# Three VectorE gate factors moved ahead of the first scans, with the sigmoid kept unhalved in a third column

## The edit

`tf` gets a third column. The sigmoid is no longer halved by doubling its divisor: column 2 holds the sigmoid itself, and a further instruction puts 0.5 + 0.5 * sigmoid into column 0. The scale factors read column 2, with factors 0.2 in place of 0.4. The two decay instructions become plain products and wait for the third count of `tf_ready`. `output_scales` moves from behind the first two scans to ahead of `decays`. In `thresholds`, the second threshold is the first one negated and waits for it, where it was made from the PSUM bank again.

```diff
-        tf = sb("tf", [P, 2, NB])
+        tf = sb("tf", [P, 3, NB])
...
-                dve.tensor_scalar(tf[:, 1], tf[:, 1], 1.0, 2.0, ALU.add, ALU.mult).then_inc(tf_ready, 1)
+                dve.tensor_scalar(tf[:, 1], tf[:, 1], 1.0, None, ALU.add).then_inc(tf_ready, 1)
                 dve.wait_ge(tf_ready, 1)
-                dve.reciprocal(tf[:, 0], tf[:, 1]).then_inc(tf_ready, 1)
+                dve.reciprocal(tf[:, 2], tf[:, 1]).then_inc(tf_ready, 1)
+                dve.wait_ge(tf_ready, 2)
+                dve.tensor_scalar(tf[:, 0], tf[:, 2], 0.5, 0.5, ALU.mult, ALU.add).then_inc(tf_ready, 1)
...
-                dve.tensor_scalar(out_scale[:, :], tf[:, 0], 0.4, 0.8, ALU.mult, ALU.add).then_inc(scale_ready, 1)
+                dve.tensor_scalar(out_scale[:, :], tf[:, 2], 0.2, 0.8, ALU.mult, ALU.add).then_inc(scale_ready, 1)
...
             def decays():
-                dve.wait_ge(tf_ready, 2)
+                dve.wait_ge(tf_ready, 3)
                 dve.wait_ge(edecay_ready, 2)
...
-                dve.scalar_tensor_tensor(decay[:, :, :], tf_cols, 0.5, edecay_cols, ALU.add, ALU.mult).then_inc(decay_ready, 1)
+                dve.tensor_tensor(decay[:, :, :], edecay_cols, tf_cols, ALU.mult).then_inc(decay_ready, 1)
...
-                dve.tensor_scalar(thr[:, 1], bank[TOTAL_BANK][:, 0:2], -1.0 / (DFF * C), 0.7, ALU.mult, ALU.mult).then_inc(thr_ready, 1)
+                dve.wait_ge(thr_ready, 1)
+                dve.tensor_scalar(thr[:, 1], thr[:, 0], -1.0, None, ALU.mult).then_inc(thr_ready, 1)
...
             clip_first_keys(dve, 0)
             input_gates()
+            output_scales()
             decays()
             forward_chunk(0, 0, DEN, 0)
             forward_chunk(0, 0, DEN, 1)
-            output_scales()
             clip_keys(dve, 1)
```

More of the change, by code:

```diff
@@ L725, in input_gates @@
                 dve.wait_ge(cond_exped, 1)
-                dve.tensor_scalar(tf[:, 1], tf[:, 1], 1.0, 2.0, ALU.add, ALU.mult).then_inc(tf_ready, 1)
+                dve.tensor_scalar(tf[:, 1], tf[:, 1], 1.0, None, ALU.add).then_inc(tf_ready, 1)
                 dve.wait_ge(tf_ready, 1)
-                dve.reciprocal(tf[:, 0], tf[:, 1]).then_inc(tf_ready, 1)
+                dve.reciprocal(tf[:, 2], tf[:, 1]).then_inc(tf_ready, 1)
+                dve.wait_ge(tf_ready, 2)
+                dve.tensor_scalar(tf[:, 0], tf[:, 2], 0.5, 0.5, ALU.mult, ALU.add).then_inc(tf_ready, 1)
             def output_scales():
                 dve.wait_ge(tf_ready, 2)
-                dve.tensor_scalar(out_scale[:, :], tf[:, 0], 0.4, 0.8, ALU.mult, ALU.add).then_inc(scale_ready, 1)
-                dve.tensor_scalar(mask_scale[:, :], tf[:, 0], 0.4 * EXTRA_SCALE, 0.8 * EXTRA_SCALE, ALU.mult, ALU.add).then_inc(scale_ready, 1)
-                dve.tensor_scalar(bank[DVE_BANK][:, NEG_AT:NEG_AT + NB], tf[:, 0], -0.4, -0.8, ALU.mult, ALU.add).then_inc(scale_ready, 1)
+                dve.tensor_scalar(out_scale[:, :], tf[:, 2], 0.2, 0.8, ALU.mult, ALU.add).then_inc(scale_ready, 1)
+                dve.tensor_scalar(mask_scale[:, :], tf[:, 2], 0.2 * EXTRA_SCALE, 0.8 * EXTRA_SCALE, ALU.mult, ALU.add).then_inc(scale_ready, 1)
+                dve.tensor_scalar(bank[DVE_BANK][:, NEG_AT:NEG_AT + NB], tf[:, 2], -0.2, -0.8, ALU.mult, ALU.add).then_inc(scale_ready, 1)
             def decays():
-                dve.wait_ge(tf_ready, 2)
+                dve.wait_ge(tf_ready, 3)
                 dve.wait_ge(edecay_ready, 2)
@@ L740, in decays @@
                 tf_cols = tf[:, 0:1, :].broadcast_to([P, LAYERS * NC, NB])
-                dve.scalar_tensor_tensor(bank[DVE_BANK][:, 0:ND].rearrange("p (a b) -> p a b", b=NB), tf_cols, 0.5, edecay_cols, ALU.add, ALU.mult).then_inc(decay_psum, 1)
-                dve.scalar_tensor_tensor(decay[:, :, :], tf_cols, 0.5, edecay_cols, ALU.add, ALU.mult).then_inc(decay_ready, 1)
+                dve.tensor_tensor(bank[DVE_BANK][:, 0:ND].rearrange("p (a b) -> p a b", b=NB), edecay_cols, tf_cols, ALU.mult).then_inc(decay_psum, 1)
+                dve.tensor_tensor(decay[:, :, :], edecay_cols, tf_cols, ALU.mult).then_inc(decay_ready, 1)
             def selection_constants():
```

## What the kernel has to compute

```python
tf = sigmoid(sum(time_emb, axis=-1))
decay = exp(-exp(w)) * (0.5 + 0.5 * tf)
# forward and reverse: a = a * decay + ek * v ;  b = b * decay + ek
num = nf + nb - ek * v + euk * v
den = df + db - ek + euk
base = sigmoid(r) * (num / maximum(den, 1e-8))
out = base * (0.8 + 0.2 * tf)
# layer 0: x = x + routed_expert_ffn(out) ; layer 1: x = x + ternary_gelu_ffn(out)
# ternary weights: sign(w) where |w| >= 0.7 * mean(|w|), else 0
```

## Where the time went without the edit

| | |
|---|---|
| median of 3 runs | 96.22 us (96.18 to 97.87) |
| the profiled execution's own time | 96.18 us |
| its span | 94.3 us |
| TensorE matmul busy | 89.2 us (95%) |
| VectorE busy | 80.5 us (85%) |
| ScalarE busy | 79.6 us (84%) |
| GpSimd busy | 69.1 us (73%) |
| chain that ended last | PE 75%, ACT 10%, DVE 5% |
| granted TensorE clock, mean | 0.999 of full speed |

### Profiler output for the unedited kernel

How to read it: one execution, slowest core, us unless ns; L and a number is a source line. 1 busy time by engine, 2 the same in 40 slices (tenths; PEclk the granted TensorE clock), 3 DMA queues, 4 the chain that set the end, 5 groups by cost and what they waited for, 6 DMA issues and landing times.

```text
span 94.3 us, 1983 instructions
## 1 busy us (share of the span) xinstructions
PE 89.2 (95%) x619; PEld 83.7 (89%) x619; DVE 80.5 (85%) x184; ACT 79.6 (84%) x147; POOL 69.1 (73%) x92
## 2 busy tenths in 40 slices
PE   3799999999999999999999999999999999999980
PEld 3699999999998987988888998988999799999970
DVE  1399999999999999999999999999999996556630
ACT  2746989999999996999799998998999999999200
POOL 5077899999999999999998958799643605465600
PEclk9999999999999999999999999999999999999999
DMA  1899998000000000993000000000000000006033
GB/s 48 299 309 387 417 427 351 0 3 3 0 0 0 0 3 7 189 196 59 0 0 0 3 7 0 0 0 0 0 7 0 0 0 0 0 3 222 7 111 111
DMA packets 3930, 7.48 MB, mean 79 GB/s; under 512 B 464, under 2 KB 2768, under 8 KB 3664
## 3 DMA queue, kind: packets, MB, share of 16 engines
q1 hardware_dynamic: 3344, 6.16, 17.3%
q0 software_dynamic: 288, 1.05, 5.7%
q10 hardware_dynamic: 288, 0.15, 0.5%
HBM read 5.26 MB, written 1.05 MB: 67 GB/s over the span
## 4 chain that ended last, share of the span: by engine, by line
PE 75%; ACT 10%; DVE 5%; issue 3%; DMA 3%; POOL 1%; DVEq 0%; ACTq 0%
PE bank L1005 17%; PE bank L1110 17%; PE bank L1076 11%; PE bank L1137 11%; PE bank L1060 9%; PE bank L1016 3%; DMA vec<-in_vectors_dram 3%; PE bank L1024 2%; PE bank L1047 2%; POOL h_lo L304 1%; ACT L692 1%; ACT L654 1%; ACT L652 1%; DVE hm L881 1%; ACT run L538 1%
## 5 line engine op out<-in xcount | busy, mean ns | idle before, releaser
L779 DVE TENSOR_TENSOR_SCAN run<-bank,kv 128x256 f32<-128x256 f32 x32 | 20.0, 670 | 0.1
L304 POOL TENSOR_TENSOR h_lo<-h,h_hi 128x512 fp32r<-128x512 f32 x9 | 12.0, 1334 | 10.1 <-ACT h_hi L311 8.2
L1005 PE MATMUL bank<-ident 128*128 128x128 f32 x130 | 17.6, 301 | 1.5 <-POOL ident L393 1.5
L1005 PEld LDWEIGHTS bank<-ident 128*128 128x128 f32 x130 | 16.8, 159 | 1.5 <-POOL ident L393 1.5
L1110 PE MATMUL bank<-xin_hi,w1T 128*128 128x256 f32 x64 | 16.1, 291 | 0.1
L1137 PE MATMUL bank<-h_hi,w2T 128*128 128x256 f32 x64 | 15.9, 288 | 0.1
L1110 PE MATMUL bank<-xin_lo,w1T 128*128 128x256 f32 x64 | 15.6, 282 | 0.0
L1137 PE MATMUL bank<-h_lo,w2T 128*128 128x256 f32 x64 | 15.6, 282 | 0.0
L1060 PE MATMUL bank<-num,AT 128*128 128x256 f32 x64 | 15.3, 382 | 0.0
L1076 PE MATMUL bank<-hm,BT 128*128 128x256 f32 x64 | 14.7, 382 | 0.1
L614 ACT ACTIVATE h<-bank,vec 128x256 f32<-128x256 f32 x32 | 13.0, 480 | 1.3 <-PE bank L1110 0.9
(11 more groups left out here) (112 smaller groups left out, 181.4 us busy)
## 6 DMA issues: line engine op xcount, KB each, us to landing
w_nat<-in_w_dram SPq DMA_DIRECT2D x2, 1024.0 KB, 8.3
x_nat<-in_x_dram SPq DMA_DIRECT2D x4, 256.0 KB, 5.0
w_sign<-w_below POOLq DMA_DIRECT2D x2, 512.0 KB, 5.4
FT<-in_fside_dram SPq DMA_DIRECT2D x3, 256.0 KB, 4.6
out_dram<-outb SPq DMA_DIRECT2D x3, 256.0 KB, 2.1
AT<-in_A_dram SPq DMA_DIRECT2D x1, 512.0 KB, 10.0
BT<-in_Bw_dram SPq DMA_DIRECT2D x1, 512.0 KB, 10.7
out_dram<-outb SPq DMA_DIRECT2D x2, 128.0 KB, 1.7
```

What stands on the lines that cost most here:

```text
L304: eng.tensor_tensor(h_lo[:, b % 2, 2 * j:2 * j + 2], h32[:, b % 2, 2 * j:2 * j + 2], h_hi[:, b % 2, 2 * j:2 * j + 2].bitcast(F32), ALU.sub ...
L779: dve.tensor_tensor_scan(run[:, r, c, q], decay_ps[:, l, c, b:b + 1].broadcast_to([P, T]), kv[:, b, c, q], 0.0, ALU.mult, ALU.add).then_in ...
L1005: pe.transpose(bank[MISC_BANK][:, 0:P], ident[:, :], ident[:, :])
```

## Expected

The prediction took TensorE to bound the kernel. It summed -0.1 + 0.1 to 0.2 us on VectorE and 0 to 0.2 us on the end, and forecast no change, 96.2 us, range 95.9 to 96.6 us.

## Measured

New time over old: 1.010, so slower.

The changed kernel takes 97.18 us (median of 4 runs, 97.09 to 97.28) against 96.23 us before. The ratio is 1.010, with a 95% interval of 1.0081 to 1.012: 0.95 us slower, within 2%, but clear of the noise. One of the four runs before took 97.87 us, 1.6 us over the other three, and the ratio leaves it out. The forecast was 96.2 us, in a range of 95.9 to 96.6.

What follows compares the result with a forecast made beforehand.

Steps and rivals of the forecast that it cites:

- TensorE bounds the kernel; VectorE later costs: At the first gate logits: TensorE's transposes (21.87 us) and VectorE's first ratio (21.57 us) arrive nearly together; only later VectorE costs.
- The first scan begins some 0.4 us later: At the start: one dependent step of 0.19 us and three small instructions delay the first scan 0.4 us from 4.77 us.
- That delay vanishes in a stall behind GpSimd: After the first scans: item 1's clip takes over VectorE's hold by GpSimd, ending near 7.3 us against 7.42.
- The dependent threshold adds at most 0.19 us: Behind the first ratio on VectorE: the second threshold, waiting for the first, adds at most 0.19 us.
- Between 0 and 0.2 us on the end: At the kernel's end: VectorE's sum of -0.1 + 0.1 to 0.2 us moves the end by 0 to 0.2 us.
- The rival, a delay from the start growing to 2 us: No hold by GpSimd: the scans' 0.4 us delay passes the first ratio and grows, 98.2 us; chance 0.03.

## Looking back

### Why the prediction was wrong

**The main cause.** The second weight threshold was made from the first one in SBUF instead of from the PSUM bank, and in that form VectorE was held until GpSimd's sum next to it had ended. A 128x2 instruction took 1.30 us in place of 0.15 us. With only this edit in the old kernel, the runs at full clock took 97.24 and 97.29 us against 96.16 us; with only this edit taken out of the changed kernel, it took 96.04 us.

**"TensorE bounds the kernel; VectorE later costs": held, but at another place.** With the threshold put back TensorE waited for no VectorE work in the profile, and the kernel was nearly level (96.04 against 96.16 us). With VectorE 0.98 us late, TensorE stood 0.44 us at the expert products of item 1, and the end came 0.86 us later. The prediction looked for this meeting at the first gate logits, where it put the end of TensorE's identity transposes at 21.87 us. The thresholds stand behind those logits on VectorE, so their cost reached TensorE only later, between 30.6 and 33.5 us. The 21.87 us is also a figure of one execution: the transposes ended at 20.74 us in the changed kernel, where TensorE stood 0.60 us for the ratio without loss: with the negation made by a two-input instruction there was no such stand, and the kernel took 97.05 us all the same. Why they end at different times stays open.

**"The first scan begins some 0.4 us later": mis-sized.** It began at 5.02 us against 4.77, 0.25 us later. The first of these small instructions had itself begun 0.04 us earlier (4.11 against 4.15), so the added work took 0.29 us, where 0.4 us was forecast.

**"That delay vanishes in a stall behind GpSimd": held.** The moved scale factor fell from 0.82 to 0.17 us, the clip of item 1 took over the hold (0.92 us in place of 0.41) and ended at 7.13 us where 7.3 was forecast. VectorE was 0.29 us early after it, where 0.1 was forecast. How early depends on when GpSimd's product starts, which differs between traces: in the changed kernel it started at 5.56 us, 0.11 earlier than before. With the threshold put back it ran from 5.88 to 7.15 us, the clip ended at 7.43, and nothing was gained in the trace. This half of the change is close to neutral: without the new threshold the kernel took 96.04 us, against 96.16 us before it, a ratio of 0.9984 (0.9971 to 0.9997).

**"The dependent threshold adds at most 0.19 us": this is the step that failed.** It added 1.27 us. The prediction priced it by a dependent step in the first microseconds, where GpSimd was idle. The wait costs 0.12 us of this: with the wait kept and the operand read from PSUM, the kernel took 96.10 us. The SBUF operand adds 1.15 us of hold, from the same mechanism that the prediction had just read from the 0.82 us scale factor. The row that would have told it was in the old trace: GpSimd's sum ran from 23.37 to 24.63 us, directly beside the thresholds, and both old thresholds read PSUM. The prediction placed VectorE there as "dense" and never asked what GpSimd was doing.

**"Between 0 and 0.2 us on the end": mis-sized for that reason alone.** With 1.27 us for the threshold and 0.29 us in hand, VectorE was 0.98 us late; the end came 0.86 us later in the trace and 0.95 us in the times.

**The rival, a delay from the start growing to 2 us,** did not happen: the start lost nothing, and the delay that did arise shrank a little (0.98 to 0.86) instead of growing.

That GpSimd's instruction sets the length was shown by halving its sum, with half of one own term left out: the threshold, itself unchanged, fell from 1.30 to 0.76 us, and the kernel took 96.61 us. That SBUF operands and the wait are not slow by themselves is shown at the start of the changed kernel, where an instruction of the same form took 0.17 us with GpSimd idle. Nor is the hold tied to instructions with one input: with the negation made by an instruction with two SBUF inputs, that instruction took 1.18 us and the kernel 97.05 us, in one run. By the Trainium skill ("SBUF — State Buffer", section SBUF: two separate sides) the pair of SBUF ports that VectorE and GpSimd share is an exclusive lock, kept for a whole instruction; the traces agree, with VectorE's end 0.02 to 0.03 us behind GpSimd's in each of four kernels. By the Trainium skill ("VectorE: DVE Perf Modes", section Why PSUM operands drop a tier) the two-port mode, in which one tensor is read by both of VectorE's SBUF read ports, is ruled out by a PSUM operand; the trace agrees, with 0.16 us for the PSUM form beside the same sum.

### What to carry to other kernels

Before a tiny VectorE instruction is moved or its operand changed from PSUM to SBUF, read what GpSimd does at that moment: an all-SBUF form can cost the rest of GpSimd's running instruction, whatever its own size. Price an instruction from a row at its own place in the timeline, not from an equal one where the neighbour engine is idle. A hold shows as VectorE busy time, with no idle time and no releaser named, and mostly as "issue" in the chain (1.18 of the 1.30 us here): look for a 128x2 or 128x4 instruction near 1 us that ends with one of GpSimd.

### What the runs showed of the hardware

Recorded starts do not tell who is held when they are nearly equal. In the changed kernel the second threshold is recorded at 23.06 us and GpSimd's sum at 23.07, and VectorE was held. The kernel whose second threshold waits and reads PSUM shows the other outcome. Its first decay product (L743, two SBUF inputs, result in PSUM) is recorded at 4.95 us, behind GpSimd's clip at 4.94, and took 0.17 us, so it was not held; the clip took 0.44 us, against 0.40 in the kernel before. The second decay product (L744, result in SBUF), which starts when the clip is under way, took 0.37 us in place of 0.17 and ended at 5.40 us, 0.02 us after the clip (5.38). Timeline of all engines:

```profile
4.94 0.44 POOL L226 TENSOR_SCALAR kv<-ek_raw 128x256 f32<-128x256 f32 x1 [2.94 <-ACT ek_raw L533]
4.95 0.17 DVE L743 TENSOR_TENSOR bank<-edecay,tf 128x16 f32<-128x16 f32 x1
5.03 0.37 DVE L744 TENSOR_TENSOR decay<-edecay,tf 128x16 f32<-128x16 f32 x1
```

With the threshold edit alone in the old kernel, TensorE's identity transposes were done early and it then stood 1.04 us for the first ratio (0.60 us in the changed kernel, where the clock stayed at 1.00). The granted clock then fell. Rows of that kernel's busy table by stretch; the columns are the stretch in us, its length, busy us of TensorE, its weight loads, VectorE, ScalarE and GpSimd, the granted clock, the DMA share and GB/s:

```profile
20.80:21.80 1.00, 0.03 (x1) 0.03 (x1) 0.81 (x3) 1.00 (x5) 1.00 (x2) 1.00 0.03 8
21.80:24.00 2.20, 2.20 (x14) 2.06 (x15) 2.13 (x8) 2.17 (x6) 2.20 (x4) 0.89 0.01 4
24.00:26.00 2.00, 2.00 (x6) 1.45 (x6) 2.00 (x4) 1.86 (x5) 1.92 (x2) 0.50 0.00 0
```

0.50 is the lower level, 1.2 GHz. Two of that kernel's four runs had a mean clock of 0.98, and so had runs of the kernel before (97.90 us at 0.982, 97.70 us at 0.979). The other two, at 1.0, were slower than the kernel before all the same (97.24 and 97.29 us), so the clock is no part of the explanation above.
